# First stage of a fused four-block kernel: chunks as interleaved chains, two layer norms folded behind products, residual terms added from PSUM

## What was changed

VectorE adds each attention or ternary product from PSUM to X with one fused multiply and add for each tile; ScalarE no longer writes the normalised term, and GpSimd no longer adds it. The means are left out of these sums and kept in `top.shift`, which the last stage subtracts. Of layer norms two and three only the moments are taken ahead of the products: X itself is transposed, the Hadamard matrix and the mean of the query weights come with their column means removed, and the deviation enters the later terms (`top2`, `small2`, `small3`). The copies out of PSUM after the transposes go from VectorE to ScalarE, and GpSimd writes the normalised third input (N), which only the next stages read. The sum of the exponentials reads the whole 128 x 1024 tile instead of two halves of 64 x 512. The order of each engine is written out, so that chunks are at different steps. The small tiles of a chunk are no longer shared between the layer norms.

```diff
...
-                    for a in range(2):
-                        last = nc.vector.tensor_reduce(
-                            den[c][SEG * a:SEG * a + SEG, :],
-                            expS[c][SEG * a:SEG * a + SEG, :, SEG * a:SEG * a + SEG], AX.X, ALU.add)
-                    last.then_inc(sm["s1_sum"], 1)
+                    nc.vector.tensor_reduce(den[c][:, :], expS[c][:, :, :], AX.X, ALU.add).then_inc(sm["s1_sum"], 1)
...
+                def add1(c):
+
+                    dve.wait_ge(sm["s1_ostd"], done[c])
+                    nc.vector.reciprocal(ors1[c][:, :], ostd1[c][:, :]).then_inc(sm["s1_orstd"], 1)
+                    dve.wait_ge(sm["s1_orstd"], done[c])
+                    for t in range(CT):
+                        last = nc.vector.scalar_tensor_tensor(out=X[c][:, t, :], in0=PS[c][:, t, :],
+                                                              scalar=ors1[c][:, t:t + 1], in1=X[c][:, t, :],
+                                                              op0=ALU.mult, op1=ALU.add)
+                    last.then_inc(sm["s1_x"], 1)
+                    nc.vector.scalar_tensor_tensor(out=top.shift[:, tiles[c]], in0=mv["s1_o"][c][:, :, 0], scalar=-1.0,
+                                                   in1=ors1[c][:, :], op0=ALU.mult, op1=ALU.mult)\
+                        .then_inc(sm["s1_shift"], 1)
...
+                    nc.vector.scalar_tensor_tensor(out=top2[c][:, :], in0=std2[c][:, :], scalar=LN_EPS,
+                                                   in1=top2[c][:, :], op0=ALU.mult, op1=ALU.max)\
+                        .then_inc(sm["s2_clipped"], 1)
...
+                    nc.vector.tensor_scalar(small2[c][:, :], mv["s2_"][c][:, :, 1], LN_EPS, LN_EPS * LN_EPS,
+                                            ALU.mult, ALU.add).then_inc(sm["s2_small"], 1)
...
+                    nc.vector.tensor_tensor(var2[c][:, :], var2[c][:, :], small2[c][:, :], ALU.add)\
+                        .then_inc(sm["s2_var"], 1)
...
+                def stats3(c):
+                    dve.wait_ge(sm["s2_x"], done[c])
+                    moments(lambda t: X[c][:, t, :], c, "s3_")
...
+                stats1(0); stats1(1); norm1(0); stats1(2); norm1(1); stats1(3)
+                norm1(2); ternary_weights(); norm1(3); mean_weights(); sums(0); sums(1)
+                ostats1(0); ostats1(1); add1(0); add1(1); stats2(0); stats2(1)
+                sums(2); sums(3); ostats1(2); ostats1(3); quantise(0); add1(2)
+                add1(3); weights_home(); clamp(0); quantise(1); stats2(2); ostats2(0)
+                quantise(2); add2(0); stats2(3); stats3(0); quantise(3); qstats(0)
+                clamp(1); qnorm(0); clamp(2); clamp(3); ostats2(1); ostats2(2)
+                add2(1); add2(2); score(0); stats3(1); norm3(0); ostats2(3)
+                norm3(1); qstats(1); add2(3); qnorm(1); stats3(2); stats3(3)
+                qstats(2); norm3(2); norm3(3); qnorm(2); qstats(3); qnorm(3)
+                score(1); score(2); score(3)
+                other_weights()
...
+                def by_channel(s, c):
+                    act.wait_ge(sm[s + "T_psum"], done[c])
+                    nc.scalar.activation(nT[c][:, :, :], PS[c][:, :, :], ACT.Copy).then_inc(sm[s + "T"], 1)
...
+                std_1(0); std_1(1); normalise1(0); std_1(2); normalise1(1); normalise1(2)
+                copy1(0); std_1(3); copy1(1); normalise1(3); copy1(2); exponential(0)
+                exponential(1); copy1(3); ostd_1(0); ostd_1(1); exponential(2); exponential(3)
+                copy2(0); std_2(0); std_2(1); copy2(1); ostd_1(2); ostd_1(3)
+                copy2(2); copy2(3); std_2(2); ostd_2(0); copy3(0); std_2(3)
+                std_3(0); qstd_3(0); normalise3(0); ostd_2(1); gained(0); ostd_2(2)
+                gelu(0); copy3(1); copy3(2); std_3(1); ostd_2(3); qstd_3(1)
+                normalise3(1); std_3(2); copy3(3); std_3(3); gained(1); qstd_3(2)
+                normalise3(2); qstd_3(3); normalise3(3); gained(2); gelu(1); gained(3)
+                gelu(2); gelu(3)
 
...
+                def normalise3(c):
...
+                    for t in range(CT):
+                        last = nc.gpsimd.tensor_scalar(n[c][:, t, :], X[c][:, t, :], mv["s3_"][c][:, t, 0:1],
+                                                       rs3[c][:, t:t + 1], ALU.subtract, ALU.mult)
+                    last.then_inc(sm["s3_n"], 1)
...
-                for s in ("s1", "s2"):
-                    for c in chunks:
-                        pool.wait_ge(sm[s + "_y"], done[c])
-                        nc.gpsimd.tensor_tensor(X[c][:, :, :], X[c][:, :, :], y[c][:, :, :], ALU.add).then_inc(sm[s + "_x"], 1)
...
+                def turned_x(s, ready, c):
...
+                    transposes(lambda t: PS[c][:, t, :], lambda t: X[c][:, t, :], top.ident[:, :])\
+                        .then_inc(sm[s], 1)
...
+                    mm(centred, top.centre[:, :], top.w_qmeanT[:, :]).then_inc(sm["centred_psum"], 1)
...
+                turned1(0); turned1(1); turned1(2); scores(0); scores(1); turned1(3)
+                attended(0); attended(1); scores(2); scores(3); turned2(0); attended(2)
+                attended(3); rotated(0); turned2(1); rotated(1); turned_q(0); turned_weights()
+                turned2(2); turned2(3); weighted(0); rotated(2); rotated(3); turned_q(1)
+                turned_q(2); turned3(0); means(0); turned_q(3); weighted(1); weighted(2)
+                turned_z(0); weighted(3); gate(0); turned3(1); turned3(2); means(1)
+                means(2); turned3(3); turned_z(1); means(3); gate(1); turned_z(2)
+                turned_z(3); gate(2); gate(3)
         ph.close()
...
+                    nc.vector.scalar_tensor_tensor(out=y_sh[n][:, :], in0=y_mv[n][:, :, 0], scalar=-1.0,
...
+                    dve.wait_ge(sm["y_shift"], n + 1)
+                    nc.vector.tensor_tensor(top.shift[:, R * n:R * n + R], top.shift[:, R * n:R * n + R], y_sh[n][:, :],
+                                            ALU.add).then_inc(sm["shift"], 1)
...
-        "hadamard": hadamard(D),
+        "hadamard": hadamard(D) - hadamard(D).mean(axis=0),
+        "centre": np.eye(D, dtype=np.float32) - np.float32(1.0 / D),
...
```

More of the change, by code:

```diff
@@ L83, in dilated_and_ternary_phase @@
         x_in = [ph.sem(f"x_in{c}") for c in chunks]
-        X = [top.X[:, CT * c:CT * c + CT, :] for c in chunks]
-        n = [top.N3[:, CT * c:CT * c + CT, :] for c in chunks]
+        tiles = [slice(CT * c, CT * c + CT) for c in chunks]
+        X = [top.X[:, tiles[c], :] for c in chunks]
+        n = [top.N3[:, tiles[c], :] for c in chunks]
         nT = [ph.sb(f"nT{c}", [128, CT, D]) for c in chunks]
-        y = nT
         u = [nT[c][:, 0, :].rearrange("p (t k) -> p t k", k=PROJ) for c in chunks]
@@ L97, in dilated_and_ternary_phase @@
         small = lambda name, *shape: [ph.sb(f"{name}{c}", [128, CT, *shape]) for c in chunks]
-        st, mv = small("st", 6), small("mv", 2)
-        rs, nb, den, std, tmp, sc = (small(name) for name in ("rs", "nb", "den", "std", "tmp", "sc"))
+        st = {s: small(f"st_{s}", 6) for s in ("s1_", "s1_o", "s2_", "s2_o", "s3_", "s3_q")}
+        mv = {s: small(f"mv_{s}", 2) for s in st}
+        std1, rs1, nb1, den, var1, ostd1, ors1 = (
+            small(name) for name in ("std1", "rs1", "nb1", "den", "var1", "ostd1", "ors1"))
+        std2, top2, sc, rsc, sq2, small2, var2, ostd2, ors2, shift2 = (
+            small(name) for name in ("std2", "top2", "sc", "rsc", "sq2", "small2", "var2", "ostd2", "ors2", "shift2"))
+        std3, rs3, small3, qvar, qstd, qrs, qnb = (
+            small(name) for name in ("std3", "rs3", "small3", "qvar", "qstd", "qrs", "qnb"))
         w = ph.sb("w", [128, D])
@@ L186, in other_weights, with weights_home @@
                         AX.X, ALU.add).then_inc(sm["mean_w"], 1)
+                    dve.wait_ge(sm["mean_w"], 1)
+                    nc.vector.tensor_scalar(top.w_qmeanT[:, :], top.w_qmeanT[:, :], 1.0 / HEADS, None, ALU.mult)\
+                        .then_inc(sm["mean_w_out"], 1)
+                def weights_home():
+                    dve.wait_ge(sm["parts_psum"], 1)
+                    dve.wait_ge(sm["centred_psum"], 1)
+                    nc.vector.tensor_copy(top.ternT[:, :, :], partsT).then_inc(sm["parts_out"], 1)
+                    nc.vector.tensor_copy(top.w_qmeanT[:, :], centred).then_inc(sm["centred"], 1)
+                def other_weights():
                     nc.vector.tensor_copy(top.lower[:, :], top.lower_f[:, :])
@@ new lines, in norm1 @@
+                def norm1(c):
+                    dve.wait_ge(sm["s1_std"], done[c])
+                    nc.vector.reciprocal(rs1[c][:, :], std1[c][:, :]).then_inc(sm["s1_rstd"], 1)
+                    dve.wait_ge(sm["s1_rstd"], done[c])
+                    nc.vector.scalar_tensor_tensor(out=nb1[c][:, :], in0=mv["s1_"][c][:, :, 0], scalar=-1.0,
+                                                   in1=rs1[c][:, :], op0=ALU.mult, op1=ALU.mult)\
```

(212 more changed lines are left out.)

171 lines of the change are left out of this document (49 added, 122 removed), and 12 rows, old and new, of the table sm.

## The computation

```python
# x: (8, 512, 128) float32
x = x + _layernorm(_L0_attn_ref(_layernorm(x)))            # dilated attention, segments of 64
x = x + _layernorm(_L0_ffn_ref(_layernorm(x), weight))     # x @ Hadamard, 4-bit quantised, @ ternary weight
x = x + _layernorm(_L1_attn_ref(_layernorm(x), ...))       # gated attention; the gate's score is
#   layernorm(mean over heads of q) -> @ w1.T -> gelu -> @ w2.T
x = x + _layernorm(_L1_ffn_ref(_layernorm(x), ...))        # causal attention, top-2 experts
# _layernorm(x) = (x - mean) / sqrt(var + 1e-5)
```

## The kernel as it stood

| | |
|---|---|
| median of 3 runs | 771.13 us (767.61 to 773.38) |
| profiled execution | 771.69 us |
| its span, granted TensorE clock | 770.0 us, 0.807 |
| busy TensorE, VectorE, ScalarE, GpSimd | 560.0, 520.1, 411.5, 238.9 us |
| last instruction of the first stage, first of the next | 171.53, 173.08 us |

### One profiled run, no edit

One profiled execution on the slowest core, in us unless ns is written; L12 is line 12 of the kernel. 1 busy time (PEld: TensorE's weight loads), 2 busy tenths in 40 slices (PEclk: granted clock), 3 DMA queues, 4 the chain that ended last, 5 costly groups with the idle time before them and its releaser, 6 DMA issues. The chain is left out here.

```text
span 770.0 us, 11701 instructions
## 1 busy us (share of the span) xinstructions
PE 560.0 (73%) x3784; PEld 312.5 (41%) x3784; DVE 520.1 (68%) x2179; ACT 411.5 (53%) x902; POOL 238.9 (31%) x387
## 2 busy tenths in 40 slices
PE   0735623975866699868999999999998768976670
PEld 0724622874745556411233333333332265543320
DVE  5596897516245377669899999999970014785883
ACT  2866066440020257701487878878788635367552
POOL 2031052001000347810244444444445301334263
PEclk9975765565695689955599999999999957898995
DMA  7000000000000018510011111111100000000001
GB/s 277 1 1 1 0 1 1 1 0 1 0 1 1 0 52 223 181 59 5 1 47 39 32 33 52 32 33 40 45 4 4 1 1 0 1 0 28 1 28 54
DMA packets 16859, 24.69 MB, mean 32 GB/s; under 512 B 3166, under 2 KB 13806, under 8 KB 16622
## 3 DMA queue, kind: packets, MB, share of 16 engines
q1 hardware_dynamic: 16222, 21.85, 9.3%
q10 hardware_dynamic: 576, 2.10, 0.7%
HBM read 13.58 MB, written 10.35 MB: 31 GB/s over the span
## 5 line engine op out<-in xcount | busy, mean ns | idle before, releaser
L1201 DVE CUSTOM_DVE_ANT_0 d_masked_S<-d_pS,d_wide_mask 128x512 bf16<-128x512 f32 (+3 forms) x512 | 217.0, 485 | 11.9 <-PE d_pS L1308 7.7
L1289 ACT ACTIVATE d_P<-d_pT 128x768 f32<-128x768 f32 (+1 forms) x192 | 165.5, 882 | 48.7 <-PE d_pT L1308 47.8
L1181 POOL TENSOR_SCALAR_AFFINE_SELECT d_P<-d_P 128x256 f32<-128x256 f32 x256 | 101.0, 406 | 170.0 <-ACT d_P L1289 170.0
L1308 PE MATMUL d_pS<-Ks,Qs 48*128 48x512 bf16 (+3 forms) x512 | 111.2, 332 | 23.7 <-DVE d_mx L1201 13.0
L1308 PE MATMUL d_pO<-d_P,V 128*32 128x512 f32 (+3 forms) x1024 | 99.3, 463 | 2.5 <-POOL d_P L1181 2.5
L1308 PE MATMUL d_pT<-Qs,Ks 51*128 51x512 bf16 (+3 forms) x512 | 71.9, 311 | 1.6 <-ACT d_mT L1259 1.6
L1640 PE MATMUL e_PE<-gate_expT,e_oT 128*128 128x512 f32 x128 | 65.6, 659 | 8.4 <-ACT Qs L1620 4.3
L416 PE MATMUL a_PS<-ident,N 128*128 128x128 f32 x96 | 22.2, 414 | 61.8 <-ACT N L316 49.9
L1308 PEld LDWEIGHTS d_pS<-Ks,Qs 48*128 48x128 bf16 x512 | 34.9, 97 | 77.3 <-DVE d_mx L1201 67.5
L1308 PEld LDWEIGHTS d_pT<-Qs,Ks 51*128 51x128 bf16 x512 | 20.7, 95 | 76.3 <-ACT d_P L1289 46.0
L405 POOL TENSOR_TENSOR X<-X,a_nT 128x1024 f32<-128x1024 f32 x8 | 19.5, 2432 | 91.6 <-ACT a_nT L316 91.6
(11 more groups left out here) (263 smaller groups left out, 1028.2 us busy)
## 6 DMA issues: line engine op xcount, KB each, us to landing
Qs<-q_stack SPq DMA_DIRECT2D x32, 192.0 KB, 3.0
q_stack<-Qp SPq DMA_DIRECT2D x8, 384.0 KB, 2.5
X<-in_x_dram ACTq DMA_DIRECT2D x4, 512.0 KB, 7.8
q_stack<-Qp SPq DMA_DIRECT2D x8, 256.0 KB, 2.5
out_dram<-e_moe SPq DMA_DIRECT2D x4, 512.0 KB, 2.6
w_qkvT<-in_w_qkvT_dram SPq DMA_DIRECT2D x1, 1536.0 KB
Ks<-k_stack SPq DMA_DIRECT2D x32, 48.0 KB, 3.1
q_stack<-Qp SPq DMA_DIRECT2D x8, 128.0 KB, 2.1
```

The lines of the kernel that those rows point to most:

```text
L1181: last = nc.gpsimd.affine_select(out=view, in_=view, compare_op=ALU.is_ge, fill=0.0, base=0, pattern=[[0, 2], [1, 128]], channel_multiplie ...
L1201: last = nc.vector.tensor_tensor_reduce(out=out_[:, at:at + w], in0=src[:, at:at + w], in1=wide_mask[:, 512 - w:512], scale=1.0, scalar=LO ...
L1289: nc.scalar.activation(P[pair % 4][:, :, P_AT[unit]:P_AT[unit] + w], pT[(3 * pair + unit) % 2][:, :, 0:w], ACT.Exp, scale=float(HD4) ** -0 ...
L1308: return nc.tensor.matmul(out, lhsT, rhs, start=start, stop=stop)
```

## Timing with the edit

Run time went down by 4.7%.

| | before | after |
|---|---|---|
| median | 771.48 us (767.61 to 773.38) | 732.18 us (730.63 to 732.84) |
| span of the profiled execution | 770.0 us | 730.8 us |
| second stage begins | 173.1 us | 139.5 us |
| stages two to five | 596.9 us | 591.3 us |

The ratio is 0.953, 95% interval 0.9491 to 0.957. Of the 39.2 us of span, 33.6 lie in the first stage and 5.6 behind it. Single executions of the unchanged kernel ran from 759.43 to 775.09 us over the whole case, and both of its profiles are of slower ones (771.69 and 772.02 us), so these differences may be somewhat large.

The account below looks back on a forecast made before the run. VectorE was to bound the first stage: 8 + 114 + 9 + 12 = 143 us, plus 3 us beside GpSimd, about 146 instead of 172, a gain of 26 us. Predicted 745 us for the kernel, between 736 and 759.

Parts of the forecast that it names:

- interleaved chains: First stage: interleaved chains can lay the last stretch, 126 to 172 us, where VectorE works only 17.19 us, under the others.
- VectorE's work: First stage: VectorE's own sum hardly moves, from 115.80 us to about 114 us, and becomes the bound.
- the start: First stage: VectorE's first work comes after the load of x, at about 8 us.
- the gain behind the first stage: Later stages: they should keep their times but for one small operation a batch in the projection.
- 9 for the first exponentials: First stage: VectorE waits some 9 us for the first exponentials.
- 12 of other waits and tail: First stage: about 12 us of tail and smaller waits while the last chunk goes through its gate product.
- 3 of disturbance by GpSimd: First stage: 3 us where GpSimd's 32 normalisations of 784 ns get in VectorE's way.
- The term of work: VectorE, first stage: loses 14.4 us of copies and some 8 us; gains 18 us of fused additions, about 3 of small operations.
- a few operations that go: VectorE: shared second shift and reciprocals of norms two and three go; with operations stretched beside GpSimd's additions, some 8 us.
- The danger named: First stage: fixed orders block each other, GpSimd's normalisations end last; stage 176 us, kernel 775 us; slower by over 1% 0.02.

## Looking back

### Why the prediction was right in direction and too small in size

The main cause of the measured gain is that VectorE, the busiest engine of the first stage, waits less: its idle time fell from 57.3 to 29.4 us, 27.8 of the 33.6 us by which the stage became shorter; the other 5.8 us are less work. Either half of the change fills most of that idle time by itself. With the old step by step order and the new operations the stage already ended at 145.7 us instead of 173.1, 27.4 us earlier, with 36.4 us idle; with the old operations and interleaved chunks (and the early first moments) it ended at 151.6, with 39.0 idle.

In the step by step order, 22.0 of the 27.4 us lie in the two stretches from the finished x to the first result of the product behind it: 17.7 us became 8.9, and 23.3 became 10.2. There the second and third layer norm no longer stand, as normalised copies, between x and its transposes. TensorE had waited for ScalarE's copies, at 3.2 us for each chunk (1.30 us idle before the transposes of the third chunk), and now works while VectorE takes the moments. This reading is from the traces: no run put the normalised copies back alone.

Point by point:

- The forecast was that chunks in interleaved chains lay the waiting of VectorE under other work, and it gave no separate gain to the operations that stood between the steps. The direction was right, the credit only in part. Interleaving is worth 6.2 us on top of the new operations (145.7 to 139.5), and 21.5 us without them, together with the early first moments and the sum over the full tile (173.1 to 151.6). The two halves fill the same idle time, so their gains do not add.
- The forecast of 745 us missed by 12.8 us. Three of its terms make 12.1 of them: VectorE's work, put at 114 us and measured at 110.0; the start, put at 8 us and measured at 5.5; and the gain behind the first stage, put at nothing and measured at 5.6.
- The forecast let VectorE bound the stage at 146 us: 8 us until x is there, 114 of work, 9 for the first exponentials, 12 of other waits and tail, 3 of disturbance by GpSimd. Measured: 5.5, 110.0 and 24.0 in all for the rest (139.5 less 115.5), against 24 forecast. That the rest agrees is in part luck: the wait for the first exponentials was 4.9 us and not 9, the 3 us beside GpSimd are mostly absent, and the waits for the last scores alone took 9.4. Nor is VectorE a full bound: with the copies out of PSUM put back on it, 13.4 us more work than in a comparable order moved the stage's end by only 7.1.
- The start was misread. In the trace before, VectorE's first wait, to 8.1 us, ends with the load of the Hadamard matrix (`DVE ident_bf L154 <- DMA hadamard<-in_hadamard_dram: 8.1, 1, 8.1`), because the ternary weights came first. The changed kernel issues the load of x at the same time, 0.80 us, takes the moments of x first, and begins at 5.48.
- The term of work was mis-sized in its small parts. As forecast, the copies took 14.6 us away and the fused additions brought 17.2; and the operations that GpSimd's additions held up in the kernel before had lost 7.4 us, of the 8 that the forecast took for them and for a few operations that go. Summed over the groups of its operations, VectorE comes to 119.7 us before and 116.7 after, 3.0 less where the forecast had about 1.4 less. Its busy time, which counts an instant once, fell by 5.8; it lies 3.9 us under the sum of the groups before and 6.7 under it after, so more of the short operations overlap their neighbours.
- In the interleaved order the additions on GpSimd would have cost VectorE more. With the additions alone put back there, VectorE lost 17.2 us of work and its busy time fell by only 2.5, so the eight additions stretch its operations by about 14.7 us. The fused additions therefore cost it only those 2.5 us net. The same run ended its stage at 140.1 us, against 139.5 for the changed kernel and 137.4 for its operations in a comparable order, so moving the additions is worth between nothing and 2.7 us, where two profiles of one kernel differ by 1.9.
- The Trainium skill, "SBUF — State Buffer", section "Who interferes with whom", says that a VectorE instruction with two SBUF inputs contends with a GpSimd instruction that reads SBUF, and that one with at most one SBUF input (outside VectorE's two-port modes) does not. For two inputs the traces agree: a sum of 128x8 with both inputs in SBUF took 2.21 us beside an addition of 2.34, while eight fused additions with one input in PSUM took 2.16 us, both with and without GpSimd's normalisations beside them. Operations with a single SBUF input were held as well (0.20 became 2.32 us); whether they ran in a two-port mode no trace here shows. Beside the normalisations, which come in pieces of 0.8 us, the longest delay of a small operation was 0.28 us (0.17 to 0.45), so the 3 us put down for them are mostly not there.
- The forecast kept stages two to five at their times. This step failed: they took 591.3 instead of 596.9 us. The last two stages gave 2.5 and 3.0 us of that. A second profile of the unchanged kernel has them at 283.0 and 148.0 us, the changed kernel's are 283.1 and 148.1, and five variants of it, with an order or a part of the change undone, agree within 0.2 us. So this is no gain of the change: the first profile had a lower granted clock there, 0.89 and 0.79 instead of 0.90 and 0.81. Single executions of the unchanged kernel spread from 759.4 to 775.1 us; a range whose lower end lay 4 us above the result had no room for that. Whether the change also moves the clock of the second and third stage on average stays open: its own five variants had 591.4 to 595.2 us behind the first stage, the two profiles of before 596.9 and 595.3.
- The danger named, fixed orders that block each other and GpSimd ending last, did not come: VectorE waited 2 us or less at a time between the first sums and the last scores, and GpSimd was done 6.4 us before the stage ended.

What stays open is how the 12 to 14 us that the operations give in the interleaved order divide. Copies on VectorE alone cost 7.1 us there and additions on GpSimd 2.7; the norms are only the difference, 4.4 us. That is far less than the 22.0 us of the step by step order, so how much the folded norms are worth depends on what else fills the same idle time.

### What to carry to other kernels

Before judging a reordering, follow the step by step path once. An operation that only scales and shifts ahead of a linear product can move behind it, and what it frees here is more than its own time: the engines on either side of it can overlap. Two measures that fill the same idle time do not add, so their gains must be sized together, as idle time left over, not one by one. And where runs of a kernel spread by 2%, a change of one stage is read from that stage's end in the profile, and the range for the whole time must carry the spread of the other stages.

### What the runs showed of the hardware that was not expected

- One GpSimd addition of 128x1024 with both inputs in SBUF (2.34 us) made a 0.17 us VectorE operation with two SBUF inputs last 2.21 us. Eight of them cost VectorE 14.7 us of its busy time in the interleaved order, and about half as much in the kernel before. Operations with one SBUF input were held in the same way: a scaling of 128x64 took 2.32 us instead of 0.20, a cast of 128x128 1.11 instead of 0.22.
- A copy of 128x1024 out of PSUM took 1.02 us on ScalarE in one instruction and 1.22 us on VectorE, so moving it cost ScalarE less than it gave VectorE.
- In seven of eight profiles, one of the unchanged kernel among them, the last two stages took 283.0 to 283.1 and 148.0 to 148.2 us; in the eighth 285.6 and 151.1, at a granted clock 0.01 and 0.02 lower.
